# Interleaved key and value pieces in PSUM, partition maxima by TensorE instead of GpSimd, and fills half a step apart, in a cross-attention and expert-FFN block

## The chip, the cores and the metric

One core of a Trainium2 chip runs the whole block in one launch. The metric is the device time of one execution in microseconds (us), lower is better; the spans of the profile are a little shorter than that time.

## What is computed

`x` has 8 sequences of 128 tokens with 128 features, the context 8 sequences of 77 tokens. Cut to what matters:

```
q = layernorm(x) @ wq.T ; k = ctx @ wk.T ; v = ctx @ wv.T      # 16 heads of 8 features
                                                   # heads are rows of the reshape (b, 16, s, 8)
x = x + softmax(mask(q k^T / sqrt(8))) v @ wproj.T
h = layernorm(x)
gate: sigmoid(h @ gate_w.T), best 2 of 4 groups, best 8 of 32 experts, weights summing to 2.5
x = x + sum_e weight_e * down_e(silu(gate_e h) * up_e h) + shared expert    # 32 experts, dense
```

The kernel evaluates all 32 experts on all tokens and weighs them, in two halves of 512 tokens.

## The kernel before

**Halves and pieces.** The batch is cut in two halves of four sequences. Queries, keys and values of a half are made in *pieces*, each of which fills one PSUM bank: a query piece holds 4 of the 16 feature blocks `c` (128x512), a key or value piece 6, 6 or 4 blocks of 77 rows (128x462 or 128x308). There are 20 pieces; in order, k0 (pieces 0 to 2), first of v0 (3), q0 (4 to 7), rest of v0 (8, 9), then for the second half k1 (10 to 12), q1 (13 to 16), v1 (17 to 19). `FIRST` is 10. Below, k1a, k1b, k1c are 10 to 12, q1a to q1d 13 to 16, v1a to v1c 17 to 19.

**What a piece costs.** TensorE computes it (`project`, fp32, four 32-row groups for each block), ScalarE scales it by a power of two and writes the fp16 high half to `high` (`high_half`, L435), VectorE computes the low half from PSUM and `high` and writes it into `KF`, `VF` or `QF` (`low_half`, L726). `KF` and `VF` are laid out with the 16 blocks innermost (`(r c)`: row, then block), while the bank holds block after block (`(c r)`), so that one key or value element goes to every 32nd byte.

**Scaling.** The power of two comes from the largest absolute value of the weights and of the context. VectorE reduces each partition (`magnitudes`, `amax` 128x4); GpSimd takes the maximum over the 128 partitions and gives it to all of them (`partition_all_reduce`, L345, `aall`); VectorE makes `fac` and `flow` of it (`factors`), on which every `high_half` and `low_half` waits. Expert weights have the same at L374 (`wmax` from ScalarE, L453, to `wall`), used by `weight_factors` and by the fp16 split of the weights on ScalarE (`wh`, L398) and GpSimd (L354, L359).

**Attention.** 16 steps `t`, 8 a half, each two heads of four sequences. A step is: `scores(t+3)` on TensorE (L904, L905); `shift` on VectorE (row maximum L560, difference `Sm` L561, frees the scores' banks); two exponentials on ScalarE (`exps`, `Ph` fp16 L391 and `P32` L392); low half `Pl` on GpSimd (L370); `turn` on TensorE (transposes, L921); their copies to `PT` (L483 on ScalarE, L333 on VectorE for t < 3 and then on ScalarE); `weigh` (L936); `divide` (L574 to L577). Each engine has its own list, written out by hand, and works it through in order; a semaphore wait holds up all that stands behind it.

**Fills.** The second half's pieces are made between the steps of the first. The table `FILL` gives the place: key `t` is at the end of step `t` on TensorE, key `t - 0.5` ahead of its `turn`. VectorE does the low half of a fill at `t` in step t+1 ahead of `shift`, and that of `t - 0.5` behind `shift`. All fills use bank 7 (`MISC`), so each waits until the low half of the one before is written. `x` turns the normalised rows of the second half, and `v0` and `v1` turn its values.

**After attention.** The output of a half goes through DRAM (L315, L317) to be laid out anew once its eight `divide` are done; `post` then does the projection, the second norm, the gate. The rest is the FFN: 34 units of `up`, `routing` and `down` (L1020 to L1044).

Of the kernel before, what the change touches and what calls it, by code (L numbers as in the profile page):

```python
# [13 lines left out]
P = 128  # L14
# [32 lines left out]
HEADROOM = 16384.0  # L47

# [19 lines left out]
def block_kernel(nc, x, ctxT, wattn, gwT, gbias, eg, eu, ed, cf32, cbf16, cf16, csel, out):  # L68
# [3 lines left out]
    with ExitStack() as ctx:  # L72
# [27 lines left out]
        wall = sb("wall", [P, 2])  # L100
# [92 lines left out]
        wall_ready = sem("wall_ready")  # L193
# [10 lines left out]
        aall_ready = sem("aall_ready")  # L204
# [47 lines left out]
        def piece_of(i):  # L252
# [20 lines left out]
        FILL = {0: FIRST, 0.5: FIRST + 1, 1: FIRST + 2, 1.5: "x", 2: FIRST + 3, 2.5: FIRST + 4, 3: FIRST + 5, 4: FIRST + 6,  # L273
                4.5: FIRST + 7, 5: FIRST + 8, 6: FIRST + 9, 6.5: "v0", 7: "v1"}
# [12 lines left out]
        def _(sp):  # L287
# [5 lines left out]
            sp.dma_start(cf[:, :], cf32).then_inc(s_cf, 16)  # L293
# [42 lines left out]
        def _(pool):  # L336
            nc.gpsimd.memset(KZ[:, :].rearrange("p f g n -> p (f g n)").bitcast(F32), 0.0).then_inc(kz_zero, 1)
# [25 lines left out]
            for t in range(NT):  # L363
# [19 lines left out]
        def _(act):  # L383
# [38 lines left out]
            act.dma_start(wat[:, :, :], wattn).then_inc(s_ctx, 16)  # L422
            def widen(kind, blocks, sign):
# [84 lines left out]
        def _(v):  # L508
# [73 lines left out]

            def weight_factors():

                v.wait_ge(wall_ready, 1)
                link(nc.vector.tensor_scalar(wpow[:, :], wall[:, :], 2.0 ** -60, None, ALU.max))
# [174 lines left out]
            def filled(at):  # L761
# [6 lines left out]
                elif what:  # L768
# [345 lines left out]
```

## Time and profile before

| | |
|---|---|
| median of 3 runs | 218.5 us (216.25 to 219.04) |
| the profiled execution: time | 217.92 us |
| its span | 216.1 us |
| mean granted TensorE clock | 0.874 of full speed |
| busy: TensorE, VectorE, ScalarE, GpSimd | 73%, 71%, 44%, 21% of the span |

The profile is one execution; 1.8 us of its time lie outside the span. The profile names TensorE's matmuls PE and its weight loads PEld, VectorE DVE, ScalarE ACT, GpSimd POOL and SyncE SP; L12 is line 12. A fp32 matmul has two records.

### The profile page before, as it was taken

What the parts mean: (1) busy time and instruction counts of PE and PEld (TensorE: products, weight loads), DVE (VectorE), ACT (ScalarE), POOL (GpSimd) and SP (SyncE); (2) the same over time, 40 slices, a digit from 0 to 9 for tenths busy, and PEclk for the clock granted to TensorE, in tenths of its full rate; (3) what the DMA queues carried; (4) which work ended last, traced back from release to release, by engine and by line L of the source; (5) the groups of instructions that cost most, each with busy time, mean ns of one, the idle gap of its engine ahead of it and who ended that gap; (6) DMA issues with size and microseconds to landing.
All of it is one profiled execution on the core that took longest, in us unless ns stands there. A gap on an engine that the chain in (4) does not pass through costs nothing.

```text
span 216.1 us, 4794 instructions
## 1 busy us (share of the span) xinstructions
PE 158.4 (73%) x1940; PEld 121.9 (56%) x1940; DVE 154.1 (71%) x374; ACT 96.2 (44%) x145; POOL 46.1 (21%) x41
## 2 busy tenths in 40 slices
PE   0820564734797487597646579999999999999992
PEld 0810563524586376486536537776766667666761
DVE  0408989997876767999874985887699666655661
ACT  2302266581428949789543262224732432223220
POOL 8000000420050962659829100000000000000000
PEclk9995589695569969889955599999999999999999
DMA  6920047000020000002000012000000010000001
GB/s 191 360 109 0 3 78 270 0 3 0 3 58 5 0 3 3 0 36 66 5 0 0 0 52 49 3 2 0 5 0 0 0 52 0 0 0 5 0 0 49
DMA packets 4950, 7.60 MB, mean 35 GB/s; under 512 B 2912, under 2 KB 3168, under 8 KB 4544
## 3 DMA queue, kind: packets, MB, share of 16 engines
q1 hardware_dynamic: 4480, 6.46, 9.5%
q10 hardware_dynamic: 448, 0.84, 1.5%
q8 instruction: 15, 0.25, 0.4%
q14 instruction: 7, 0.06, 0.1%
HBM read 5.61 MB, written 1.05 MB: 31 GB/s over the span
## 4 chain that ended last, share of the span: by engine, by line
PE 49%; DVE 28%; issue 11%; ACT 5%; DMA 5%; ACTq 0%; POOL 0%
PE ps L1044 14%; PE ps L1022 6%; PE ps L1021 6%; PE ps L1020 6%; PE ps L858 5%; DVE KF L726 4%; PE ps L1033 3%; PE ps L921 3%; DVE mx L560 2%; DVE VF L726 2%; DVE Sm L561 2%; ACT high L435 2%; DMA wat<-wattn 2%; DMA CT<-od 2%; DVE xn L545 2%
## 5 line engine op out<-in xcount | busy, mean ns | idle before, releaser
L498 ACT ACTIVATE sg<-ps,winv 128x512 f32<-128x512 f32 x34 | 23.4, 688 | 50.7 <-PE ps L1022 50.6
L1044 PEld LDWEIGHTS ps<-eds,hw 128*128 128x128 f32 x272 | 35.4, 192 | 6.2 <-DVE hw L831 1.6
L823 DVE SCALAR_TENSOR_TENSOR h<-ps,winv,sg 128x512 f32<-128x512 f32 x32 | 24.0, 749 | 19.2 <-ACT sg L498 19.1
L1044 PE MATMUL ps<-eds,hw 128*128 128x128 f32 x272 | 36.3, 276 | 0.5 <-DVE hw L831 0.5
L370 POOL TENSOR_TENSOR Pl<-P,Ph 128x616 f16<-128x616 f32 x16 | 21.7, 1358 | 49.2 <-ACT P L392 40.8
L858 PE MATMUL ps<-ctx_sb,wpad 128*32 128x77 f32 x512 | 14.9, 293 | 15.2 <-DVE KF L726 7.1
L1020 PE MATMUL ps<-xh,wh 128*128 128x512 f16 x68 | 26.0, 382 | 0.0
L1021 PE MATMUL ps<-xl,wh 128*128 128x512 f16 x68 | 25.9, 381 | 0.0
L1022 PE MATMUL ps<-xh,wl 128*128 128x512 f16 x68 | 25.8, 379 | 0.0
L435 ACT ACTIVATE high<-ps,fac 128x462 f16<-128x462 f32 (+2 forms) x20 | 12.4, 634 | 30.0 <-PE ps L858 15.3
L831 DVE TENSOR_TENSOR hw<-h,ps 128x512 f32<-128x512 f32 x32 | 21.9, 685 | 1.1 <-PE ps L1033 0.3
L858 PEld LDWEIGHTS ps<-ctx_sb,wpad 128*32 128x32 f32 x512 | 13.1, 147 | 16.2 <-DVE KF L726 7.5
L391 ACT ACTIVATE Ph<-Sm,bias,escale 128x616 f16<-128x616 f32 x16 | 14.4, 901 | 7.9 <-DVE Sm L561 7.9
L483 ACT COPY PT<-ps 77x512 f32<-77x512 f32 x16 | 9.3, 578 | 13.6 <-PE ps L921 13.6
L392 ACT ACTIVATE P<-Sm,bias,escale 128x616 f32<-128x616 f32 x16 | 14.3, 895 | 0.0
L904 PE MATMUL ps<-cb 128*128 128x308 bf16 x32 | 10.4, 335 | 5.0 <-issue 3.4
L921 PE MATMUL ps<-ch,Ph 128*77 128x128 f16 x128 | 12.9, 259 | 1.4 <-ACT PT L333 1.4
L726 DVE SCALAR_TENSOR_TENSOR VF<-ps,flow,high 128x462 f16<-128x462 f32 (+1 forms) x6 | 11.7, 2011 | 2.2 <-ACT high L435 2.2
L561 DVE TENSOR_TENSOR Sm<-ps,mx 128x616 f32<-128x616 f32 x16 | 12.8, 799 | 0.5
L560 DVE TENSOR_REDUCE mx<-ps 128x8 f32<-128x616 f32 x16 | 12.4, 775 | 1.0 <-PE ps L905 1.0
L936 PE MATMUL ps<-VV,PT 77*128 77x17 f16 x256 | 9.2, 173 | 5.2 <-DVE On L577 5.2
L858 PE MATMUL ps<-xnT,wpad 128*32 128x128 f32 x256 | 10.1, 321 | 3.8 <-ACT xnT L463 2.2
(119 smaller groups left out, 268.1 us busy)
## 6 DMA issues: line engine op xcount, KB each, us to landing
egu<-eg SPq DMA_DIRECT2D x1, 1088.0 KB, 6.4
egu<-eu SPq DMA_DIRECT2D x1, 1088.0 KB, 8.5
eds<-ed SPq DMA_DIRECT2D x1, 1088.0 KB, 6.5
KZ<-KF SPq DMA_DIRECT2D x8, 77.0 KB, 2.1
x_sb<-x SPq DMA_DIRECT2D x4, 128.0 KB, 4.1
od<-On SPq DMA_DIRECT2D x2, 256.0 KB, 2.0
CT<-od SPq DMA_DIRECT2D x2, 256.0 KB
sel<-csel SPq DMA_DIRECT2D x1, 384.0 KB, 4.4
```

The costliest lines, as they stand in the source:

```text
L370: nc.gpsimd.tensor_tensor(Pl[:, t % BUF], P32[:, t % BUF], Ph[:, t % BUF], ALU.subtract)\
L498: nc.scalar.activation(sg[:, n % 2], ps[:, n % 2, :], ACT.Silu, scale=winv[:, 0:1]).then_inc(silu_ready, 1)
L561: nc.vector.tensor_tensor(Sm[:, t % BUF], sc, m.unsqueeze(3).broadcast_to([P, CB, CH, SKV]), ALU.subtract).then_inc(scores_used, 1)
L726: nc.vector.scalar_tensor_tensor(out=dst, in0=src, scalar=flow[:, KIND[kind]:KIND[kind] + 1], in1=tmp, op0=ALU.mult, op1=ALU.subtract).the ...
L823: i = nc.vector.scalar_tensor_tensor(out=up_dst[:, m % 2], in0=ps[:, 2 + m % 2, :], scalar=winv[:, 1:2], in1=sg[:, m % 2], op0=ALU.mult, o ...
L831: i = nc.vector.tensor_tensor(hw[:, m % 2], h1[:, m % 2], ps[:, 4 + m % 2, :], ALU.mult)
L858: last = mm(o, wpad[:, KIND[kind], c], src, start=True, stop=True)
L921: last = nc.tensor.transpose(ps[0:SKV, 4 + part, 64 * q:64 * (q + 1)].bitcast(F16), src[:, t % BUF, q // CH, q % CH, :], ch[:, :])
L1020: mm(o, w, xh[:, hf], start=True, stop=False)
L1021: mm(o, w, xl[:, hf], start=False, stop=False)
L1022: mm(o, wlo, xh[:, hf], start=False, stop=True).then_inc(ready, 1)
L1044: last = mm(ps[:, 6, P * r:P * (r + 1)], hw[:, n % 2, P * r:P * (r + 1)], eds[:, at], start=(at == 0 and r == 0), stop=(at == UNITS - 1 an ...
```

## The change

Three things. (1) Key and value pieces stand in PSUM row by row with the blocks innermost (`(r c)`): TensorE writes 77 results 24 bytes apart (16 in a piece of four blocks) instead of next to each other, and ScalarE and VectorE walk the bank from front to back; VectorE's writes to `KF` and `VF` are then 77 runs of 12 bytes (8), a run every 32 bytes. (2) Both maxima over partitions go by TensorE: a transpose of `amax` to 4x128 in PSUM, a maximum and a product with an identity on VectorE (`peaks`), a matmul with ones (`peaks_to_all`); `aall` is copied from there by VectorE, and `factors` now goes beside the first norm's steps. No custom instruction is left on GpSimd. The one for the expert weights is turned ahead of step 0; its second half is a fill of its own, `"p"`, at 0, followed by `weight_factors` on VectorE. The load of `cf` (identity and small tables) goes from SP's queue to ScalarE's, behind `wat`. (3) `FILL` has the keys at 0.5, 1, 1.5, the rows at 2, and the queries at 2.5, 3, 3.5, 4 (before: keys 0, 0.5, 1; rows 1.5; queries 2, 2.5, 3, 4); what stands at 4.5 and later is as it was.

```diff
-            src = ps[:, bank, 0:SKV * n].rearrange("p (c r) -> p c r", c=n)
-            tmp = high[:, i % RING, 0:SKV * n].rearrange("p (c r) -> p c r", c=n)
+            src = ps[:, bank, 0:SKV * n].rearrange("p (r c) -> p r c", c=n)
+            tmp = high[:, i % RING, 0:SKV * n].rearrange("p (r c) -> p r c", c=n)
             dst = KF if kind == "k" else VF
-            return kind, src, tmp, dst[:, hf].rearrange("p (r c) -> p c r", c=C)[:, first:first + n]
+            return kind, src, tmp, dst[:, hf].rearrange("p (r c) -> p r c", c=C)[:, :, first:first + n]
...
-        FILL = {0: FIRST, 0.5: FIRST + 1, 1: FIRST + 2, 1.5: "x", 2: FIRST + 3, 2.5: FIRST + 4, 3: FIRST + 5, 4: FIRST + 6,
-                4.5: FIRST + 7, 5: FIRST + 8, 6: FIRST + 9, 6.5: "v0", 7: "v1"}
+        FILL = {0: "p", 0.5: FIRST, 1: FIRST + 1, 1.5: FIRST + 2, 2: "x", 2.5: FIRST + 3, 3: FIRST + 4, 3.5: FIRST + 5,
+                4: FIRST + 6, 4.5: FIRST + 7, 5: FIRST + 8, 6: FIRST + 9, 6.5: "v0", 7: "v1"}
...
-            nc.gpsimd.partition_all_reduce(aall[:, :], amax[:, :], P, bass.bass_isa.ReduceOp.max).then_inc(aall_ready, 1)
...
+            def peaks(k, bank, n):
+                v.wait_ge(peaks_turned, k + 1)
+                link(nc.vector.tensor_reduce(peak[0:n, k:k + 1], ps[0:n, bank, PEAK:PEAK + P], axis=AX.X, op=ALU.max))
+                v.wait_ge(s_cf, 16)
+                nc.vector.tensor_scalar(pdiag[0:n, k, 0:n], identf[0:n, 0:n], peak[0:n, k:k + 1], None, ALU.mult)\
+                    .then_inc(peaks_ready, 1)
...
+            peaks(0, 6, 4)
             some_of(rows, 3)
-            all_of(factors())
+            beside(factors(), rows)
             all_of(rows)
...
             all_of(shift(2))
+            peaks(1, MISC, 2)
...
                         else:
+                            o = o[:, 0:SKV * n].rearrange("p (r c) -> p r c", c=n)[:, :, c - first]
                             src = ctx_sb[:, hf, SKV * g:SKV * (g + 1)]
...
+            def peaks_over_rows(k, bank, src, n):
+                pe.wait_ge(s_cf, 16)
+                nc.tensor.transpose(ps[0:n, bank, PEAK:PEAK + P], src, identf).then_inc(peaks_turned, 1)
+
+            def peaks_to_all(k, bank, n):
+                pe.wait_ge(ones_set, 1)
+                pe.wait_ge(peaks_ready, k + 1)
+                mm(ps[:, bank, PEAK + P:PEAK + P + n], ones[0:n, :], pdiag[0:n, k, 0:n], start=True, stop=True)\
+                    .then_inc(peaks_spread, 1)
...
                     if what == FIRST:
                         pe.wait_ge(piece_ready, FIRST)
+                        pe.wait_ge(wfac_ready, 1)
...
-            for i in range(3):
-                project(i)
+            project(0)
+            pe.wait_ge(amax_ready, 2)
+            peaks_over_rows(0, 6, amax[:, :], 4)
+            project(1)
+            peaks_to_all(0, 6, 4)
+            project(2)
...
             scores(2)
+            pe.wait_ge(wmax_ready, 2)
+            peaks_over_rows(1, MISC, wmax[:, :], 2)
             for t in range(NT):
```

**TensorE at the head.** Before, from the start of the program to the first query piece (`L858` is `project`, `L863` the rows turned):

```order
L858 MATMUL ps<-ctx_sb,wpad 32x77 [waits wpad_ready,s_ctx]
L858 MATMUL ps<-ctx_sb,wpad 32x77 x63
L858 MATMUL ps<-ctx_sb,wpad 32x77 [waits wpad_ready]
L858 MATMUL ps<-ctx_sb,wpad 32x77 x23
L863 MATMUL ps<-cf,xn 128x128 [waits xn_ready,s_cf]
```

The same place now:

```order
L872 MATMUL ps<-ctx_sb,wpad 32x77 [waits wpad_ready,s_ctx]
L872 MATMUL ps<-ctx_sb,wpad 32x77 x23
L877 MATMUL ps<-cf,amax 4x128 [waits s_cf,amax_ready]
L872 MATMUL ps<-ctx_sb,wpad 32x77 x24
L882 MATMUL ps<-pdiag,ones 128x4 [waits peaks_ready,ones_set]
L872 MATMUL ps<-ctx_sb,wpad 32x77 x16
L872 MATMUL ps<-ctx_sb,wpad 32x77 [waits wpad_ready]
L872 MATMUL ps<-ctx_sb,wpad 32x77 x23
L887 MATMUL ps<-cf,xn 128x128 [waits xn_ready,aall_ready]
```

The transpose of the maxima stands behind piece 0 and the matmul that spreads them behind piece 1; pieces 1 to 3 wait behind both.

**VectorE from the end of step 0 (the copy of `PT`) into step 2.** Before:

```order
L333 COPY PT<-ps 77x512 [waits pT_psum]
L726 SCALAR_TENSOR_TENSOR KF<-ps,flow,high 128x6x77 [waits piece_high]
L560 TENSOR_REDUCE mx<-ps 128x8 [waits exps_ready,scores_ready]
L561 TENSOR_TENSOR Sm<-ps,mx 128x616 [waits dve]
L726 SCALAR_TENSOR_TENSOR KF<-ps,flow,high 128x6x77 [waits piece_high]
L333 COPY PT<-ps 77x512 [waits pT_psum]
```

Now:

```order
L339 COPY PT<-ps 77x512 [waits pT_psum]
L594 TENSOR_SCALAR wpow<-ps 128x2 [waits peaks_spread]
L595 TENSOR_SCALAR wpow<-wpow 128x2 [waits dve]
L597 TENSOR_SCALAR winv<-wpow 128x2 [waits dve]
L598 RECIPROCAL wfac<-wpow 128x2
L599 TENSOR_SCALAR wfac<-wfac 128x2 [waits dve]
L560 TENSOR_REDUCE mx<-ps 128x8 [waits exps_ready,scores_ready]
L561 TENSOR_TENSOR Sm<-ps,mx 128x616 [waits dve]
L734 SCALAR_TENSOR_TENSOR KF<-ps,flow,high 128x77x6 [waits piece_high]
L339 COPY PT<-ps 77x512 [waits pT_psum]
```

The first key piece of the second half has moved behind `weight_factors` and behind the shift of step 4; the second has left this step.

**TensorE in steps 3 and 4, from q1b on.** Before, q1b (fill 2.5) ran ahead of the turn of step 3. What follows is from that turn (L921) to `scores(8)`:

```order
L921 MATMUL ps<-ch,Pl 77x128 x8
L936 MATMUL ps<-VV,PT 128x17 [waits o_ready,pT_low,pT_high]
L936 MATMUL ps<-VV,PT 128x17 x15
L858 MATMUL ps<-xnT,wpad 32x128 [waits piece_ready]
L858 MATMUL ps<-xnT,wpad 32x128 x15
L904 MATMUL ps<-cb 128x308 [waits scores_used]
L905 MATMUL ps<-KZ,QF 128x308
L904 MATMUL ps<-cb 128x308
L905 MATMUL ps<-KZ,QF 128x308
L921 MATMUL ps<-ch,Ph 77x128 [waits pT_low,pT_high,low_ready]
```

Now, from the same turn (`L931` and `L932` are the scores):

```order
L948 MATMUL ps<-ch,Pl 77x128 x8
L963 MATMUL ps<-VV,PT 128x17 [waits o_ready,pT_low,pT_high]
L963 MATMUL ps<-VV,PT 128x17 x15
L872 MATMUL ps<-xnT,wpad 32x128 [waits piece_ready]
L872 MATMUL ps<-xnT,wpad 32x128 x15
L931 MATMUL ps<-cb 128x308 [waits scores_used]
L932 MATMUL ps<-KZ,QF 128x308
L931 MATMUL ps<-cb 128x308
L932 MATMUL ps<-KZ,QF 128x308
L872 MATMUL ps<-xnT,wpad 32x128 [waits piece_ready]
L872 MATMUL ps<-xnT,wpad 32x128 x15
L948 MATMUL ps<-ch,Ph 77x128 [waits pT_low,pT_high,low_ready]
```

The piece behind the turn of step 3 was q1c and is now q1b; q1c has come ahead of the turn of step 4, and q1d stays behind it.

## Rows read from the trace of the kernel before

**Rows 1.** Stretches: us; PE, PEld, DVE, ACT, POOL busy (records); PE's clock; DMA share, GB/s.

```profile
16.00:21.30 5.30, 0.00 (x0) 0.00 (x0) 4.26 (x24) 1.59 (x3) 0.39 (x1) 0.50 0.00 0
...
129.00:216.10 87.10, 82.40 (x520) 57.21 (x520) 57.43 (x132) 26.67 (x39) 0.00 (x0) 1.00 0.04 11
```

**Rows 2.** The chain that ended last, its first 27 us: start, us, what.

```profile
5.86 0.71 DVE amax L733
6.57 9.42 issue
16.00 0.40 POOL aall L345
...
20.15 1.12 DVE xn L545 x4
21.26 2.08 DVE KF L726
...
24.07 0.48 ACT xnT L463
```

**Rows 3.** Timeline of TensorE and SyncE at the head: start, us, what.

```profile
1.96 0.58 SPq L293 DMA_DIRECT2D cf<-cf  x1
...
6.17 5.82 PE L858 MATMUL ps<-ctx_sb,wpad 128*32 128x77 f32 x176 [6.17 <-ACT wpad L426]
```

**Rows 4.** DMA issues: KB each, us from issue to landing.

```profile
cf<-cf SPq DMA_DIRECT2D x1, 73.5 KB, 4.1
```

**Rows 5.** Groups by line, shapes apart: busy us, mean ns.

```profile
L726 DVE SCALAR_TENSOR_TENSOR KF<-ps,flow,high 128x462 f16<-128x462 f32 x4 | 8.4, 2198 | 1.4 <-ACT high L435 1.4
...
L726 DVE SCALAR_TENSOR_TENSOR QF<-ps,flow,high 128x512 f16<-128x512 f32 x8 | 6.2, 771 | 3.8 <-ACT high L435 3.6
...
L726 DVE SCALAR_TENSOR_TENSOR KF<-ps,flow,high 128x308 f16<-128x308 f32 x2 | 3.2, 1618 | 0.8 <-ACT high L435 0.8
```

**Rows 6.** Timeline of GpSimd, 45 to 63 us.

```profile
45.56 1.35 POOL L370 TENSOR_TENSOR Pl<-P,Ph 128x616 f16<-128x616 f32 x1 [2.22 <-ACT P L392]
52.82 0.37 POOL L374 PARTITION_ALL_REDUCE wall<-wmax  x1 [5.92 <-issue]
60.96 2.86 POOL L370 TENSOR_TENSOR Pl<-P,Ph 128x616 f16<-128x616 f32 x2 [7.77 <-issue]
```

**Rows 7.** Timeline of VectorE and ScalarE, 38 to 52 us.

```profile
38.60 0.73 DVE L560 TENSOR_REDUCE mx<-ps 128x8 f32<-128x616 f32 x1
...
41.80 2.00 ACT L453 ACTIVATE wl<-egu 128x2176 f32<-128x2176 f32 x1
...
43.49 0.79 DVE L560 TENSOR_REDUCE mx<-ps 128x8 f32<-128x616 f32 x1
...
49.18 2.14 DVE L726 SCALAR_TENSOR_TENSOR KF<-ps,flow,high 128x462 f16<-128x462 f32 x1
```

**Rows 8.** Timeline of TensorE, 51 to 90 us.

```profile
51.37 1.77 PE L858 MATMUL ps<-ctx_sb,wpad 128*32 128x77 f32 x48 [6.40 <-DVE KF L726]
...
62.73 1.19 PE L858 MATMUL ps<-xnT,wpad 128*32 128x128 f32 x32
...
76.11 0.29 PE L904 MATMUL ps<-cb 128*128 128x308 bf16 x1 [3.36 <-issue]
...
89.04 0.49 PE L870 MATMUL ps<-ch,VF 128*77 128x64 f16 x8 [2.18 <-DVE VF L726]
```

**Rows 9.** Timeline of ScalarE, 73 to 95 us.

```profile
74.54 0.68 ACT L435 ACTIVATE high<-ps,fac 128x512 f16<-128x512 f32 x1
...
94.14 0.58 ACT L483 COPY PT<-ps 77x512 f32<-77x512 f32 x1 [1.01 <-PE ps L921]
```

**Rows 10.** The chain that ended last, 94 to 103 us.

```profile
94.93 1.00 DVE On L577
95.95 2.01 DMA od<-On
...
102.02 1.17 PE ps L948 x8
```

More of the change, by code:

```diff
@@ L47 @@
 HEADROOM = 16384.0
+PEAK = 256
 def pieces():
@@ L97, in block_kernel @@
         maskneg = cb[:, P:P + CH * SKV]
-        wall = sb("wall", [P, 2])
+        ones = sb("ones", [4, P])
+        peak = sb("peak", [4, 2])
+        pdiag = sb("pdiag", [4, 2, 4])
         wpow = sb("wpow", [P, 2])
@@ L192, in block_kernel @@
         wmax_ready = sem("wmax_ready")
-        wall_ready = sem("wall_ready")
+        ones_set = sem("ones_set")
+        peaks_turned = sem("peaks_turned")
+        peaks_ready = sem("peaks_ready")
+        peaks_spread = sem("peaks_spread")
+        aall_ready = sem("aall_ready")
         wfac_ready = sem("wfac_ready")
@@ L336, in _ @@
         def _(pool):
+            nc.gpsimd.memset(ones[:, :], 1.0).then_inc(ones_set, 1)
             nc.gpsimd.memset(KZ[:, :].rearrange("p f g n -> p (f g n)").bitcast(F32), 0.0).then_inc(kz_zero, 1)
@@ L422, in _ @@
             act.dma_start(wat[:, :, :], wattn).then_inc(s_ctx, 16)
+            act.dma_start(cf[:, :], cf32).then_inc(s_cf, 16)
             def widen(kind, blocks, sign):
@@ L581, in divide @@
                 yield
+            def peaks(k, bank, n):
[4 more added lines that the diff above has]
+                    .then_inc(peaks_ready, 1)
             def weight_factors():
[L585 to L586 removed]
+                v.wait_ge(peaks_spread, 2)
+                link(nc.vector.tensor_scalar(wpow[:, :], ps[:, MISC, PEAK + P:PEAK + P + 2], 2.0 ** -60, None, ALU.max))
                 link(nc.vector.tensor_scalar(wpow[:, :].bitcast(I32), wpow[:, :].bitcast(I32), 0x7F800000, None,
@@ L736, in factors @@
             def factors():
+                v.wait_ge(peaks_spread, 1)
+                i = nc.vector.tensor_copy(aall[:, :], ps[:, 6, PEAK + P:PEAK + P + 4])
+                i.then_inc(aall_ready, 1)
+                yield
                 v.wait_ge(aall_ready, 1)
@@ L767, in filled @@
                     nc.vector.tensor_copy(xnT[:, 1], ps[:, MISC, :]).then_inc(xnT_ready, 1)
+                elif what == "p":
+                    weight_factors()
                 elif what:
@@ L804, in _ @@
                 now[0] = t
-                if t == 2:
-                    weight_factors()
                 some_of(stage, n)
@@ L848, in project @@
                 kind, hf, first, n, bank = PIECES[i]
-                m = P if kind == "q" else SKV
                 for c in range(first, first + n):
                     for g in range(GROUPS):
-                        o = ps[QUAD * g:QUAD * (g + 1), bank, m * (c - first):m * (c - first + 1)]
+                        o = ps[QUAD * g:QUAD * (g + 1), bank]
                         if kind == "q":
-                            o = o.rearrange("p (x n) -> p x n", n=NH)
+                            o = o[:, P * (c - first):P * (c - first + 1)].rearrange("p (x n) -> p x n", n=NH)
                             src = xnT[:, hf].rearrange("p (x n) -> p x n", n=BH)[:, :, NH * g:NH * (g + 1)]
                         else:
+                            o = o[:, 0:SKV * n].rearrange("p (r c) -> p r c", c=n)[:, :, c - first]
                             src = ctx_sb[:, hf, SKV * g:SKV * (g + 1)]
@@ L883, in fill @@
                     project(what)
+                elif what == "p":
+                    peaks_to_all(1, MISC, 2)
                 elif what == "x":
```

10 lines of the change are left out of this document (1 added, 9 removed).

## The prediction

> **What bounds the kernel now.** I read the engines by stretches first. From 129 us to the end TensorE is busy 82.40 of 87.10 us at the full clock [rows 1]: the FFN is TensorE's, and the change touches nothing in it. What can move is the part ahead of it. There I followed the chain that ended last, then the timelines of each engine.
>
> At the head, the partition maxima of VectorE end at 6.57 us, and the chain shows 9.42 us in which nothing visible runs, until GpSimd's reduction of 0.40 us; `factors` and the norm follow, then `xn`, the first key low half and the copy of `xnT` [rows 2]. TensorE has its pieces 0 to 3 by then and stands still.
>
> In the middle the chain goes from fill to fill: TensorE makes a piece, ScalarE its high half, VectorE its low half, and the next piece waits for the bank. A key or value low half of 462 elements takes 2198 ns, one of 308 takes 1618, while a query's 512 take 771 [rows 5]: 4.76, 5.25 and 1.51 ns an element. TensorE waited 6.40 us for one of them at 51.37, 2.18 for another at 89.04 [rows 8].
>
> At the end of the attention the output of the first half leaves at 95.95 and is back at 102.02, where the projection begins at once [rows 10]. From there on all is one chain. So I ask how much earlier the eighth `divide` (94.93 us) comes, and let the rest follow unchanged.
>
> **The head.** Context and weights land, pieces start at 6.17; 176 records take 5.82 us [rows 3], 33 ns each. Piece 0 has 48 records, 1.6 us, so TensorE reaches the new transpose at 7.8. `cf` must be there: before it was issued at 1.96 [rows 3] and landed 4.1 us later [rows 4], at 6.1; now it is issued about as early but behind two larger loads of its queue, and I take it as there by 7.8. The transpose of 128 columns, its maximum and the small product cost no more than some 0.3 us each (VectorE's 24 small records at the head average 4.26 / 24 = 0.18 us [rows 1]): 8.7. Piece 1 (1.6 us from about 8.1) ends at 9.7, the spreading matmul and its latency give 10.0, and VectorE, done with the statistics then, copies `aall` at 10.2 instead of getting it at 16.4. That is 6.2 us. `factors` and the norm's steps were one row of dependent instructions at 0.2 us each, from 16.4 to 20.15 (3.7 us) [rows 2]; interleaved, seven pairs share a step and five steps stand alone, 2.4 us: 1.3 more. `xn` to `xnT` went through the first low half: the low half began at 21.26 and took 2.08, and the copy came at 24.07 [rows 2].
>
> What does a low half cost now? No row has runs of six. By element, an isolated one costs 4.76 ns and one in a row 1.51 [rows 5]. If the first of a run pays the one and the others the other, 77 x (4.76 + 5 x 1.51) = 0.95 us, and for runs of four 77 x (4.76 + 3 x 1.51) = 0.72 us. The bounds are 0.70 (462 at the query's rate; nothing says that it could be below) and the 2.20 of today. I take 0.95, since it is between the rows and uses both. The Trainium skill, SBUF — State Buffer, in the section on Door 1 (the DMA port swizzle), says that SBUF has lines of 16 bytes and that each access that crosses to a new one pays; the price by element in these rows agrees, and by it a run of 12 bytes pays once or, where it straddles a line, twice, 0.95 to 1.2 us. The low half then gives 1.1 us, on the chain to `xnT`. **The head gives 6.2 + 1.3 + 1.1 = 8.6 us.** Pieces 4 to 7, the keys' spreading and `scores(0)` follow as before.
>
> **From there to the second half's rows.** I keep the old clock of the trace and ask what is late. The low halves of pieces 8 and 9 get 1.2 and 0.9 us shorter, so `shift(1)`, which began at 38.60, comes some 1.3 us earlier, and ScalarE's second reduction of the weights (41.80, 2.00 us and a read of 0.2) [rows 7] ends at about 42.7. But TensorE now waits for it ahead of `scores(3)`, and VectorE behind it: `shift(3)` starts at 43.9 where it was 43.49 [rows 7]. The gain is used up. The first key fill waits also for `weight_factors`, which stands behind the norm, the first `PT` copy (old: low half behind them at 49.18 [rows 7]) and takes 0.9: TensorE starts k1a at about 50.1, near the 51.37 at which it began k1b before [rows 8]. k1a is a step late. What gives back: each key fill from then on is 1.2 (the last 0.9) us shorter, and the keys stand half a step closer together. Followed through the three lists, k1a's low half ends at 53.2 (was 51), k1b's at 57.2 (55.7), k1c's at 59.5 (59.2), and q1a starts at 62.2 against 62.73 [rows 8]. **0.5 us.**
>
> **GpSimd.** The second custom reduction blocks its queue from 46.9 to 60.96 with `Pl` of step 3 behind it: 5.92 idle, 0.37 busy, 7.77 idle [rows 6]. It looks large and I cost its removal at nothing: `Pl(3)` was ready at 60.96 + 1.36 = 62.3, and the turn of step 3, which takes it, stood behind q1a and q1b on TensorE, of which the first began at 62.73 [rows 8]. The cover is the fills; by the new times the turn comes at 63.3, so the old reduction would just hold even there, and would decide if all fills were a us shorter.
>
> **Queries half a step apart.** q1c now goes ahead of the turn of step 4, so its low half is free of the four copies and the `wh` that ScalarE does in between. q1d's high half was at 74.54 [rows 9]; by the lists it comes at 72.8 and its low half ends at 73.9, and `scores(8)`, for which TensorE waited 3.36 us to 76.11 [rows 8], goes 2.2 earlier. **1.7 us beyond the 0.5.** ScalarE (exponentials, copies, `wh` in a row) is what is late next, so two half steps do not give a whole step.
>
> **Values.** v1a and v1b hide partly behind ScalarE. v1c's low half was what `values_turned` waited for at 89.04 (2.18 us) [rows 8]; shortened by 0.9, with the time that v1a and v1b save, and with the 1.01 us for which ScalarE waited for TensorE at 94.14 [rows 9] gone, the eighth `divide` gains another **2.1 us**.
>
> Sum: 8.6 + 0.5 + 1.7 + 2.1 = 12.9 us. The profiled execution took 217.92 us, 0.6 under the median of the three, so the time is 217.9 - 12.9 = **205.0 us**. The ones of GpSimd (one more small memset) cost nothing where TensorE's first matmul waits for the loads anyway.
>
> **Rivals.**
>
> *TensorE slows at writes with a step (the other side).* No row shows TensorE writing to PSUM with a step. For no cost speaks its pace: four groups write to different partitions, so at 66 ns a matmul (two records) a partition gets 77 results in 264 ns, 3.4 ns each [rows 3], more than twice what VectorE needs for elements in a row. Against it, an isolated element costs VectorE 4.76 ns [rows 5]; at that, a piece would take 1.4 times its time. With a factor f on key and value pieces, their time on the chain is 3.2 us for pieces 0 and 1, 2.6 for 2 and 3 with 0.8 of slack, 1.5 for 8 and 9 with 0.8 of slack, and about 6.3 for k1a, k1b, k1c, v1a and v1c (48 records in 1.77 us at 51.37 [rows 8] is the largest). At f = 2 that costs 3.2 + 1.8 + 0.7 + 6.3 = 12 us: 217. The kernel is slower than before from f = 2.1 on and by over 2% from f = 2.4 (222.3 us); at VectorE's ratio of 4.76 to 1.51, 3.15, it would be 233. A gain is no case, since no row has TensorE faster for it. The Trainium skill states this rule in the same section of SBUF — State Buffer: PSUM has lines of 8 bytes, and any pattern that is not contiguous slows matmuls significantly. No run here shows it; by it the pieces' writes, 24 bytes apart, would each be a line of their own.
>
> *The new waits cost more.* Two engines stop for ScalarE's reduction, `cf` may land behind the larger loads (at 10 us it costs 2.2), and k1a waits behind the whole norm, on which GpSimd now works at the same time. Speaking for it: TensorE already waited 6.40 us there [rows 8]. If k1 ends two or three us later than I have it and `cf` is late, 209 to 211.
>
> *Runs of six cost as single elements.* Then the head loses 1.1, the keys 3.3 and the values and the rest about 3: 212.4. That the layout does not do what it says is this case.
>
> *More than forecast.* TensorE was idle from 12.0 to past 21 us [rows 2, 3] ahead of the queries and had half the clock then (0.50 [rows 1]); with 4 us of idle time it may keep the full one, which makes four query pieces shorter by up to a quarter, 1.4 us, and small slips in my favour may add 2: 200 to 201.
>
> **How the numbers follow.** Forecast (201 to 209) 0.60; more 0.08; new waits 0.12; single elements 0.08; TensorE slows 0.12, of which a third stays a gain above 2%, a third comes out even, a third slower. 2% (4.4 us, about what a measurement here tells from no change) puts the bounds at 213.5 and 222.3. Faster: 0.60 + 0.08 + 0.12 + 0.06 + 0.04 = 0.90; the same 0.07 (0.02 of single elements, 0.04 of TensorE, 0.01 rest); slower 0.03. The range of 199.5 to 213 leaves out TensorE's dear end and a little on the low side.
>
> **What would show it.** In the changed profile: `aall` copied near 10.2 us and `xnT` near 15.5 (head right); 48 records of a key piece in 1.0 to 1.8 us as before (TensorE does not slow); low halves of 462 near 0.95 us; `scores(3)` and k1a with waits of some us on ScalarE's reduction and on `weight_factors`; the eighth `divide` near 82, the projection near 89 and the FFN from there as long as before. Wrong would make it above all a slower record of the key pieces, or a first `divide` row that comes early while the return from DRAM does not.

## The result, and the profile after

The changed kernel takes 204.17 us, the median of four runs (203.37 to 204.94), against 217.39 us for the kernel before in the same comparison (216.25 to 219.04): a ratio of 0.9386 [0.9295, 0.9477]. In a second comparison, six runs of the changed kernel had a median of 204.95 us, a ratio of 0.9432 [0.9391, 0.9473]. The forecast was 205.0 us. The ratios leave disturbed runs out and the medians do not, which matters for one kernel below (`f_layout`), where two of four runs count and the ratio is used. The profiled execution took 204.87 us, with a span of 203.1 us and a mean granted clock of 0.899 (before 0.874).

I read it in the order of the prediction. First the chain that ended last, from TensorE's first piece to the first query piece (start, us, what); it answers to [rows 2]:

```profile
6.36 1.77 PE ps L872 x48
8.12 0.32 PE ps L877
...
8.46 0.29 DVE peak L586
...
8.78 0.22 DVE pdiag L588
...
10.31 0.04 DVE aall L747
...
12.88 1.11 DVE xn L545 x4
14.00 0.62 DVE KF L734
...
14.70 0.56 ACT high L435
15.26 0.57 ACT xnT L463
...
15.96 5.35 PE ps L872 x128
```

No idle stretch stands ahead of `aall` any more. It is copied at 10.31 us instead of being reduced at 16.00, and `xnT` starts at 15.26 instead of 24.07. The query pieces begin at 15.96, where they began at 24.69: 8.7 us.

The low halves and the pieces, grouped by line with shapes apart (busy us, mean ns), which answer to [rows 5]:

```profile
L872 PE MATMUL ps<-ctx_sb,wpad 128*32 128x77 f32 x512 | 13.9, 274 | 11.7 <-ACT wpad L426 6.4 <-DVE wfac L599 4.1 <-DVE KF L734 0.9
...
L734 DVE SCALAR_TENSOR_TENSOR QF<-ps,flow,high 128x512 f16<-128x512 f32 x8 | 6.0, 751 | 7.2 <-ACT high L435 6.9
...
L734 DVE SCALAR_TENSOR_TENSOR KF<-ps,flow,high 128x462 f16<-128x462 f32 x4 | 2.7, 693 | 2.6 <-ACT high L435 2.6
...
L734 DVE SCALAR_TENSOR_TENSOR KF<-ps,flow,high 128x308 f16<-128x308 f32 x2 | 1.1, 526 | 0.0
```

A key piece of 462 elements takes 693 ns instead of 2198, which is 1.50 ns an element, the rate of the queries. The first row is TensorE, which now writes with a step.

The middle on TensorE, from the transpose of the weights' maxima to the projection (start, us, what, idle time and its releaser), which answers to [rows 8]:

```profile
32.82 0.37 PE L877 MATMUL ps<-cf,wmax 128*2 128x128 f32 x1 [3.94 <-ACT wl L453]
...
41.13 1.77 PE L872 MATMUL ps<-ctx_sb,wpad 128*32 128x77 f32 x48 [4.05 <-DVE wfac L599]
...
52.03 1.08 PE L872 MATMUL ps<-xnT,wpad 128*32 128x128 f32 x32 [0.54 <-DVE xnT L779]
...
63.88 0.42 PE L931 MATMUL ps<-cb 128*128 128x308 bf16 x1 [2.19 <-issue]
...
65.00 1.77 PE L872 MATMUL ps<-ctx_sb,wpad 128*32 128x77 f32 x48
...
71.67 0.74 PE L872 MATMUL ps<-ctx_sb,wpad 128*32 128x77 f32 x32 [0.46 <-DVE VF L734]
...
75.73 0.49 PE L894 MATMUL ps<-ch,VF 128*77 128x64 f16 x8 [2.68 <-DVE VF L734]
```

The 6.40 us of waiting ahead of the second key piece of the second half (for the bank) have gone, and two other waits stand ahead of the first one, 3.94 us for ScalarE's reduction of the weights and 4.05 us for the factors made of it. q1a starts at 52.03 instead of 62.73, `scores(8)` at 63.88 instead of 76.11. The wait ahead of the turn of the values is still there, 2.68 us where it was 2.18.

The chain where the output leaves, against [rows 10]:

```profile
81.96 0.65 DVE On L577
82.62 2.01 DMA od<-On
84.65 4.48 DMA CT<-od
89.17 1.17 PE ps L975 x8
```

The eighth `divide` comes 12.97 us earlier (94.93 to 81.96) and the projection 12.85 (102.02 to 89.17). From there to the end of the span it is 113.9 us, before 114.1: all of the gain is made ahead of `divide`, and none is lost behind it.

| | before | after | earlier by | forecast |
|---|---|---|---|---|
| `aall` | 16.4 | 10.3 | 6.1 | 6.2 |
| first query piece | 24.69 | 15.96 | 8.7 | 8.6 |
| q1a | 62.73 | 52.03 | 10.7 | 9.1 |
| `scores(8)` | 76.11 | 63.88 | 12.2 | 10.8 |
| eighth `divide` | 94.93 | 81.96 | 13.0 | 12.9 |

### The profile page after: what moved, and what is told of

It reads as the page before. It is cut to its first block, busy times and chain, and to the rows that moved or that the text cites. A ratio compares the mean times of both kernels' runs of the same rounds, so it can differ in the third digit from the quotient of the medians.

```text
span 203.1 us, 4810 instructions
## 1 busy us (share of the span) xinstructions
PE 155.6 (77%) x1946; PEld 118.9 (59%) x1946; DVE 141.4 (70%) x379; ACT 96.5 (48%) x145; POOL 45.5 (22%) x40
## 4 chain that ended last, share of the span: by engine, by line
PE 54%; DVE 23%; ACT 9%; issue 6%; DMA 5%; ACTq 0%; DVEq 0%
PE ps L1077 15%; PE ps L872 8%; PE ps L1055 7%; PE ps L1054 7%; PE ps L1053 7%; PE ps L1066 3%; ACT high L435 2%; DVE mx L560 2%; DVE xn L545 2%; PE ps L948 2%; DMA CT<-od 2%; DMA wat<-wattn 2%; DVE Sm L561 2%; ACT wh L397 2%; DVE QF L734 1%
## 5 line engine op out<-in xcount | busy, mean ns | idle before, releaser
L872 PE MATMUL ps<-ctx_sb,wpad 128*32 128x77 f32 x512 | 13.9, 274 | 11.7 <-ACT wpad L426 6.4
L872 PEld LDWEIGHTS ps<-ctx_sb,wpad 128*32 128x32 f32 x512 | 11.8, 135 | 13.3 <-DMA wat<-wattn 6.3
L561 DVE TENSOR_TENSOR Sm<-ps,mx 128x616 f32<-128x616 f32 x16 | 12.8, 799 | 0.5
L931 PE MATMUL ps<-cb 128*128 128x308 bf16 x32 | 10.0, 325 | 3.8 <-issue 3.8
L1066 PE MATMUL ps<-Sm,sel 96*128 96x512 bf16 x32 | 12.2, 381 | 0.7 <-ACT Sm L418 0.7
L948 PEld LDWEIGHTS ps<-ch,Ph 128*77 128x77 f16 x128 | 10.4, 141 | 3.4 <-issue 3.0
```

The costliest lines, as they stand in the source:

```text
L561: nc.vector.tensor_tensor(Sm[:, t % BUF], sc, m.unsqueeze(3).broadcast_to([P, CB, CH, SKV]), ALU.subtract).then_inc(scores_used, 1)
L872: last = mm(o, wpad[:, KIND[kind], c], src, start=True, stop=True)
L948: last = nc.tensor.transpose(ps[0:SKV, 4 + part, 64 * q:64 * (q + 1)].bitcast(F16), src[:, t % BUF, q // CH, q % CH, :], ch[:, :])
L1066: mm(ps[:, 4 + n % 2, :], sel[:, u], W3T[:, hf], start=True, stop=True).then_inc(wb_psum, 1)
```

## The experiments

Three questions were open: what each part of the change is worth, whether TensorE's steps cost anything and why the runs cost less than forecast, and whether the waits for the second maxima give back what the half steps earn. Twelve kernels ran (one of them the changed kernel again, `ctl_after`), in three comparisons with the kernel before at 217.29, 217.64 and 218.31 us.

### The layout alone

Undone in the changed kernel (`u_layout`):

```diff
-            src = ps[:, bank, 0:SKV * n].rearrange("p (r c) -> p r c", c=n)
+            src = ps[:, bank, 0:SKV * n].rearrange("p (c r) -> p c r", c=n)
```

and the same for `tmp`, `dst` and TensorE's output.

> The changed kernel with the layout alone undone: TensorE writes key and value pieces block after block again, and VectorE's low halves scatter single elements. First theory (the low halves stand on the chain): each low half of 462 goes from 0.69 back to about 2.2 us, and 1.5 us at the head, about 2 around pieces 8 and 9 (ScalarE's reduction comes later, and TensorE waits for it), 4 for the three key fills and 1.5 to 2 for the values come back: 8 to 9.5 us, about 213 us. Rival (VectorE is hidden behind ScalarE and TensorE, and the maxima carried the gain): under 4 us. Both layouts also show whether TensorE's matmuls cost more with a step of 24 bytes: if so, the 48 records of a key piece are shorter here than in the changed kernel.

Measured: 213.48 us, ratio 0.986 [0.9804, 0.9917]; 8.5 to 9.3 us more than the changed kernel by the medians (204.95 and 204.17), as expected. The same groups of lines in it:

```profile
L872 PE MATMUL ps<-ctx_sb,wpad 128*32 128x77 f32 x512 | 15.6, 295 | 12.9 <-ACT wpad L426 6.9 <-DVE wfac L599 2.6 <-DVE KF L734 2.5
...
L734 DVE SCALAR_TENSOR_TENSOR KF<-ps,flow,high 128x462 f16<-128x462 f32 x4 | 8.5, 2216 | 2.6 <-ACT high L435 2.6
```

VectorE pays 2216 ns for the old order. TensorE does not pay for the new one: its mean is 274 ns with the step and 295 without. The mean mixes the two clocks; at one level the pieces are equal. 48 records take 1.77 us at half clock in both kernels (65.00 in the changed one, 71.88 here), and 80 records take 1.54 in both at full clock (24.07 and 26.73). At full clock 48 records of this kernel stand nowhere by themselves, but the kernel before has the old order too (v1b, before and changed):

```profile
81.49 1.01 PE L858 MATMUL ps<-ctx_sb,wpad 128*32 128x77 f32 x48 [0.81 <-DVE VF L726]
```

```profile
68.28 1.01 PE L872 MATMUL ps<-ctx_sb,wpad 128*32 128x77 f32 x48
```

The Trainium skill, SBUF — State Buffer, in the section on Door 1 (the DMA port swizzle), says that any PSUM pattern that is not contiguous slows matmuls significantly. For fp32 results written 24 bytes apart these rows show no slowing at all, and the measurement decides.

Done alone in the kernel before (`f_layout`; TensorE's output, `src`, `tmp` and `dst` as in the change, nothing else):

> The kernel before with the interleaved layout of key and value pieces alone. First theory (low halves on the chain): 8 to 10 us shorter, about 208.5 us, as its undoing cost 8.5. Rival (in the old order part of it is covered, by GpSimd's second reduction above all): 5 to 6 us. TensorE's 48 records of a key piece take 1.0 us at the full clock and 1.8 at half, as before.

Measured: a median of 209.72 us, ratio 0.9531 [0.9432, 0.9631]. By the ratio that is 208.1 us, a gain of 10.2, and of 8 to 12.4 by the interval. Undoing it costs 9.3 to 10.3 us by the ratios, so the two agree.

### What a run of writes costs

`probe_runs` adds eleven instructions of VectorE at the very end, the low half's operation with destinations of other shapes. Its time (208.03 us, one run) says nothing, since work was added.

```diff
+PROBES = [(1, 16, 72), (1, 8, 144), (1, 4, 288), (1, 2, 432), (2, 16, 72), (3, 16, 72), ...]   # run, step, runs
+            for run, step, rows in PROBES:
+                probe(run, step, rows)
```

> The changed kernel with eleven more of VectorE's low-half instructions at its end, into a buffer that is no longer used: from PSUM and fp16 to fp16 in runs of 1, 1, 1, 1, 2, 3, 4, 6, 2, 6, 1 elements, a run every 32, 16, 8, 4, 32, 32, 32, 32, 8, 32, 32 bytes, with 72, 144, 288, 432, 72, 72, 72, 72, 216, 36, 36 runs. The time as a whole is longer by their sum and says nothing. First theory (the first element of a run costs 4.8 ns, the others 1.5, which missed the low halves of the changed kernel by a quarter: 0.69 us in place of 0.95): it is falling already. Second (the cost is by the element only if the innermost dimension is strided: any run of two or more goes at the full rate of about 1.2 to 1.5 ns): runs of 2 take no more an element than runs of 6, and single elements about 4.5 ns at any distance. Third (the cost is by the 16- or 32-byte line touched): single elements 4 bytes apart cost much less each than 32 bytes apart.

Measured, each as its own instruction (ns min/median/max, start, form), for 72 and 36 single elements 32 bytes apart, 72 pairs 32 bytes apart, and 72 runs of six 32 bytes apart:

```profile
L861 DVE SCALAR_TENSOR_TENSOR KF<-ps,flow,high x1: 510/510/510, 198.9 to 198.9; 128x72 f16<-128x72 f32 x1
```

```profile
L861 DVE SCALAR_TENSOR_TENSOR KF<-ps,flow,high x1: 369/369/369, 205.4 to 205.4; 128x36 f16<-128x36 f32 x1
```

```profile
L861 DVE SCALAR_TENSOR_TENSOR KF<-ps,flow,high x1: 368/368/368, 202.0 to 202.0; 128x144 f16<-128x144 f32 x1
```

```profile
L861 DVE SCALAR_TENSOR_TENSOR KF<-ps,flow,high x1: 669/669/669, 203.5 to 203.5; 128x432 f16<-128x432 f32 x1
```

72 pairs are quicker than 72 single elements. From 36 to 72 singles the time rises by 141 ns, so a single costs (510 - 369) / 36 = 3.9 ns above some 0.23 us for the instruction; a pair costs (368 - 228) / 72 = 1.9 ns, and in runs of six an element costs 1.0 ns. My rule in the prediction, that the first of a run pays and the others do not, is not what happens. The rest of the list, worked out in the same way:

| run | bytes from run to run | ns for one run |
|---|---|---|
| 1 | 32 | 3.9 |
| 1 | 16 | 4.3 |
| 1 | 8 | 2.2 |
| 1 | 4 | 1.1 |
| 2 | 32 | 1.9 |
| 3 | 32 | 4.1 |
| 4 | 32 | 4.0 |
| 6 | 32 | 6.1 |

Runs of 2, 4 and 6 cost the full rate; a run of three costs as much as one of four. With 0.23 us for the instruction this gives 0.70 us for 77 runs of six and 0.54 for 77 of four, and the changed kernel has 0.69 and 0.53. For single elements it gives 2.03 us for 462, where the kernel before has 2.20; that rest is not explained. The Trainium skill has a line of 16 bytes in the same section, and wants two accesses in one for the full rate. Singles 16 and 32 bytes apart (one to a line, 3.9 to 4.3 ns) and pairs (two to a line, 1.0 ns each) agree with that. Singles 8 bytes apart are also two to a line and still take 2.2 ns each, so the line alone does not give the price.

### The head's maxima

Put back on GpSimd (`u_head`), with `factors` still beside the norm:

```diff
+            pool.wait_ge(amax_ready, 2)
+            nc.gpsimd.partition_all_reduce(aall[:, :], amax[:, :], P, bass.bass_isa.ReduceOp.max).then_inc(aall_ready, 1)
...
-            peaks(0, 6, 4)
```

> The changed kernel with the maximum over partitions at the head done by GpSimd again (the one for the expert weights stays with TensorE, the interleaving of the factors with the norm stays). First theory: aall comes at about 16.4 us in place of 10.2 and all behind it shifts by that, 6.0 to 6.5 us, about 210.5 us. Rival (the later waits for ScalarE's reduction take part of the shift up): 3 to 4 us.

Measured: 207.28 us, ratio 0.955 [0.9479, 0.9621]; only 2.3 to 3.1 us more. Done alone in the kernel before (`f_head`), with `factors` beside the norm:

> The kernel before with the head's maximum over partitions alone done by TensorE (with the interleaved factors and the load of cf on ScalarE's queue); layout, fills and the second maximum stay old. First theory (what the head wins arrives whole at the end): aall at about 10.3 to 11 us in place of 16.4, xn 7 us earlier, the whole 6 to 7 us shorter, about 211 us. Rival (as undoing it cost only about 2.5 us, GpSimd's reduction is often done by 14 us): 3 to 4 us shorter than the kernel before, 214 us, while the profile of the kernel before shows aall at 16.4.

Measured: 212.07 us, ratio 0.9712 [0.9669, 0.9755], a gain of 6.2 us. `u_head` cost less than either of its two expectations. The two answers differ. One reason lies in the edits: `f_head` has the interleaving of `factors` too, forecast at 1.3 us, which `u_head` leaves in place. The trace of `u_head` shows two more. Its GpSimd and its TensorE (start, us, what, idle before):

```profile
13.76 0.39 POOL L352 PARTITION_ALL_REDUCE aall<-amax  x1 [7.86 <-issue]
```

```profile
67.78 0.29 PE L930 MATMUL ps<-cb 128*128 128x308 bf16 x1 [2.19 <-issue]
...
68.41 1.01 PE L871 MATMUL ps<-ctx_sb,wpad 128*32 128x77 f32 x48
```

The wait ahead of the custom instruction is not a fixed price: GpSimd stood idle for 7.86 us here, and for 10.22 in the kernel before (up to 16.00; the 9.42 of [rows 2] count only from the end of VectorE's maxima). So `aall` comes at 14.19, 3.9 us late and not 6. Then `scores(8)` and v1a are at full clock, where the changed kernel has both at half (0.42 and 1.77 us, above). The four score records and v1a take 0.49 + 0.76 us less there. So the delay is 3.9 us up to `scores(8)` and 2.5 us where the output leaves (85.10 against 82.62).

In `b_warm` the kernel before runs a dummy of the same instruction first:

```diff
+            nc.gpsimd.partition_all_reduce(idle[:, 1], idle[:, 0], P, bass.bass_isa.ReduceOp.max).then_inc(warm, 1)
```

> The kernel before with one more reduction over partitions at the very start of GpSimd's program, on 8 zeros, ahead of the clearing of KZ. Theory (the 9.4 us between amax and aall are the loading of the custom instruction's code, which begins only when GpSimd reaches it at 5.8 us): the loading moves to the front, the real reduction starts right behind the clearing of KZ and VV, aall at 11 to 14 us, the whole 2 to 5 us shorter. Rival (the time belongs to the reduction itself): aall at 16 us or later still, since the clearing now comes behind a first one; not shorter.

Measured: 216.62 us, ratio 0.9937 [0.9883, 0.9991]: 1.7 us less, just under the 2 to 5 that I expected and near the noise. GpSimd's head in it, and its last custom instruction, for the expert weights:

```profile
8.29 0.39 POOL L341 PARTITION_ALL_REDUCE idle<-idle  x1 [7.46 <-issue]
8.73 4.21 POOL L343 MEMSET KZ<- 128x4928 f32 x1
...
13.15 0.63 POOL L347 MEMSET VV<- 77x128 f16 x1
13.44 0.35 POOL L351 PARTITION_ALL_REDUCE aall<-amax  x1
...
51.09 0.37 POOL L380 PARTITION_ALL_REDUCE wall<-wmax  x1 [5.91 <-issue]
```

The first call of the kind waits 7.46 us with its data long there, the second, behind `memset` instructions alone, waits for nothing, and the third, behind `Pl` of step 2, waits 5.91 us again. So the wait is not for the data, and the first call does not pay for all later ones. Paid first it is partly hidden, but 4.7 us of `memset` then stand behind it, and `aall` is 2.6 us earlier (13.84) instead of 6. So a part of the head's gain is one of placing and not of the engine; reordering the `memset` was not tried.

`u_serial` has `factors` in a row ahead of the norm again:

```diff
-            beside(factors(), rows)
+            all_of(factors())
```

> The changed kernel with the factors computed in a row ahead of the norm's steps, as before, in place of interleaved with them. First theory: xn comes 1.0 to 1.3 us later and the factors 0.2 us earlier; the first query piece waits for xn, so the whole is 1.0 to 1.3 us longer, ratio about 1.005 to 1.006 against the changed kernel. Rival: ScalarE's first high halves gain what the norm loses, no difference.

Measured: 208.00 us, ratio 0.9594 [0.9541, 0.9647]; 3.0 to 3.8 us more, where I expected 1.0 to 1.3. The steps themselves: `xn` starts at 14.81 in it and at 13.01 in `ctl_after`. Of that 0.54 is a later `aall` (TensorE's second piece took 1.77 us in `u_serial` and 1.40 in `ctl_after`), so 1.3 us is the row of steps, as forecast. The query pieces start 1.84 later, the output leaves 2.3 later (85.15 against 82.87), and the span ends 3.1 later. What makes 3 us of 1.8 is not settled.

### The second maxima and the half steps

The changed kernel with the second reduction back on GpSimd behind `Pl` of step 2 and the old `FILL` (`pool_second`); it is also the kernel before with the layout and the head alone:

```diff
+                if t == 2:
+                    pool.wait_ge(wmax_ready, 2)
+                    nc.gpsimd.partition_all_reduce(wall[:, :], wmax[:, :], P, bass.bass_isa.ReduceOp.max).then_inc(wall_ready, 1)
...
+        FILL = {0: FIRST, 0.5: FIRST + 1, 1: FIRST + 2, 1.5: "x", 2: FIRST + 3, 2.5: FIRST + 4, 3: FIRST + 5, 4: FIRST + 6,
```

> The changed kernel with the second maximum done by GpSimd in step 2 as before, the factors in step 2 and the fills as before (keys from 0, fourth query at 4); the first maximum and the layout stay new. It differs from late_peaks only in who does the second maximum. My prediction costed GpSimd's reduction at nothing, covered by the fills, but said that it decides once the fills are a microsecond shorter. Theory: with low halves 1.5 us shorter the cover is gone, and the turn of step 3 waits for GpSimd's low part, 2 to 5 us longer than late_peaks, 207 to 210 us. Rival (still hidden): equal to late_peaks, 205 us.

Measured: 203.45 us, ratio 0.937 [0.9332, 0.9409]. I expected a loss; there is none, and beside the changed kernel, which had 0.9432 [0.9391, 0.9473] on the same chip, rather a gain of 1.5 us, though the two intervals overlap. Its GpSimd and its TensorE:

```profile
41.65 0.37 POOL L379 PARTITION_ALL_REDUCE wall<-wmax  x1 [5.51 <-issue]
48.96 2.83 POOL L375 TENSOR_TENSOR Pl<-P,Ph 128x616 f16<-128x616 f32 x2 [6.94 <-issue]
```

```profile
47.41 1.08 PE L877 MATMUL ps<-xnT,wpad 128*32 128x128 f32 x32 [0.20 <-DVE xnT L785]
...
51.10 1.08 PE L877 MATMUL ps<-xnT,wpad 128*32 128x128 f32 x32 [1.98 <-DVE QF L740]
52.11 0.64 PE L950 MATMUL ps<-ch,Ph 128*77 128x128 f16 x8
```

GpSimd is blocked for 12.8 us again (5.51 + 0.37 + 6.94). The second row holds `Pl` of steps 3 and 4, 1.35 us or a little more each, so that of step 3 ends at about 50.3, and the turn that takes it would start at 52.11 in any case, behind q1b. The cover still holds, with 1.8 us to spare: the fills got shorter, but the reduction came earlier as well (41.65 instead of 52.82). And q1a starts at 47.41, 4.6 us earlier than at 52.03: that is what the two waits of the changed kernel (3.94 and 4.05 us) and the half step by which its keys stand later cost together. By `scores(8)` only 2.4 us of it are left (61.44 against 63.88); here `scores(8)` waits 3.36 us behind q1d, and in the changed kernel 2.19.

`late_peaks` keeps the second maxima on TensorE but behind the turns of steps 0 and 1, with `weight_factors` in step 2 and no fill waiting for them; `FILL` is the old one:

```diff
                 turn(t)
+                if t == 0:
+                    pe.wait_ge(wmax_ready, 2)
+                    peaks_over_rows(1, 6, wmax[:, :], 2)
+                if t == 1:
+                    peaks_to_all(1, 6, 2)
```

> The changed kernel with the weights' maximum moved off the path: its transpose behind the turn of step 0 and its matmul ahead of the weigh of step 0, both in bank 6, the factors in step 2, and the fills as before the change (keys 0, 0.5, 1, rows 1.5, queries 2, 2.5, 3, 4), so that neither TensorE nor the first key fill waits for ScalarE's reduction. In the changed kernel these waits stand with 3.94 and 4.05 us. First theory (they are on the chain): 3 to 5 us shorter, about 200 us. Rival (ScalarE and the half step of the queries decide): under 1 us, or longer, since the queries stand as before.

Measured: 205.03 us, ratio 0.9483 [0.9418, 0.9548]: no gain over the changed kernel, and my expectation fell. The waits are gone (the turned rows are made at 47.08), but `scores(8)` starts at 62.52 after 3.37 us of waiting, since q1d is again a whole step behind q1c. Why it stays behind `pool_second`, which has the same fills but ran in another comparison, is not settled: in the profiles the output leaves at 81.09 and 80.75.

`late_q35` adds q1d at 3.5:

> The kernel with the weights' maximum off the path (late_peaks), with the fourth query piece at 3.5 in place of 4, that is, queries at 2, 2.5, 3, 3.5. First theory (what was won at the keys was lost because the fourth query's high half stands behind the copies and wh of step 4 on ScalarE; there scores(8) waited 3.37 us): 2 to 3 us shorter than late_peaks and the changed kernel, about 202 us. Rival (the other waits of the steps 5 to 7 take it up): under 1 us.

Measured: 203.66 us, ratio 0.9351 [0.931, 0.9391]: 1.3 us less than the changed kernel on the same chip, where I expected 2 to 3. `late_all` has the values half a step apart too:

```diff
+        FILL = {0: FIRST, 0.5: FIRST + 1, 1: FIRST + 2, 1.5: "x", 2: FIRST + 3, 2.5: FIRST + 4, 3: FIRST + 5, 3.5: FIRST + 6,
+                4: FIRST + 7, 4.5: FIRST + 8, 5: FIRST + 9, 5.5: "v0", 6: "v1"}
```

> As late_q35, and the values half a step apart too: v1 at 4, 4.5 and 5, the turned values at 5.5 and 6 (before 4.5, 5, 6, 6.5 and 7). First theory (ScalarE is the bound from step 4 to step 8 and the fills only leave holes in its row of work): 1 to 2.5 us shorter than late_q35, about 200.5 us. Rival: the value pieces now stand between the engines at the busiest steps, no gain or up to 1 us longer.

Measured: 202.51 us, ratio 0.9304 [0.9263, 0.9346], the lowest of all: 2.4 us less than the changed kernel on the same chip, with intervals that do not touch. Its values:

```profile
68.06 0.74 PE L874 MATMUL ps<-ctx_sb,wpad 128*32 128x77 f32 x32
...
71.00 0.74 PE L896 MATMUL ps<-ch,VF 128*77 128x64 f16 x8 [1.55 <-DVE VF L734]
...
73.73 0.72 PE L896 MATMUL ps<-ch,VF 128*77 128x64 f16 x8
```

Both turns of the values are started by 73.73, against 77.86 in the changed kernel. The changed kernel itself ran in this comparison:

> The changed kernel itself, as control beside the three others on this chip: 204 to 205 us. The earlier runs raised a question that its profile answers too: all four kernels run with each other had aall 0.7 to 1.0 us later than the first profile of the changed kernel (10.9 to 11.2 us against 10.2). If that is this chip, the same shows here; if it is the kernels, it does not.

Measured: 204.95 us, as given above. `aall` came at 10.35, as in the first profile, while `late_q35` had it at 11.06 on the same chip, so the chip does not explain the difference. The kernels do not either: `probe_runs` is the changed kernel up to there and had it at 10.69. The late ones had TensorE's second piece in 1.77 us, the early ones in 1.32 to 1.40.

## Why the prediction was right, and where it was not

The forecast of 205.0 us is 0.8 above the one median and at the other. It is right in the head and in the mechanism of the layout. Two of the four terms were off, by 1.5 and by 1.4 us in opposite directions, and one size rested on a wrong rule. That the sum came out within 1 us is in part luck: the two errors cancelled.

**The head (8.6 forecast, 8.7 measured).** It holds step by step: `cf` was there, TensorE reached the transpose at 8.1 (forecast 7.8), `aall` came at 10.3 (10.2), seven paired steps and five single ones put `xn` at 12.88, and `xnT` at 15.26 (15.5). Alone (`f_head`), maxima and interleaving were 7.5 us of the forecast: its first query piece is 7.05 us earlier (17.64) and its projection 7.0 (95.02), but the whole kernel only 6.2. The rest is lost behind the projection: the last 87 us are as long as before, and the stretch from the projection up to them takes 27.98 us instead of 26.98, with a granted clock of 0.63 against 0.68. What lowered it was not traced.

**The low half (0.95 forecast, 0.69 measured).** The step that failed is "If the first of a run pays the one and the others the other", and with it the term for a key piece's low half, which was sized at 0.95 us. The probe shows nothing paid at the start of a run of 2, 4 or 6. The measured value is the lower bound of the working, the query's rate. The size of the error is 0.26 us for each key or value piece of 462.

**From there to q1a (0.5 forecast, 2.0 measured).** k1a went where I had it, 41.13 us (forecast 41.5), and the waits are the ones named: ScalarE's reduction, then `weight_factors`. The rest came faster: from k1a to q1a it took 10.9 us where I had 12.1. Three key fills that are cheaper by 0.26, 0.26 and 0.19 us make 0.7 us of that 1.2. The rest is about what the clock gave: I had kept the old one, and k1c's 32 records took 0.74 us where they took 1.25 (granted clock 1.00 at 48.3 us, before 0.50 at 56). The four query pieces of the head and what follows up to `scores(0)` took 0.4 less.

**GpSimd at nothing.** Right, and tested: `pool_second` shows the second reduction hidden with 1.8 us to spare. That it "would decide if all fills were a us shorter" did not come true, as the reduction moved earlier together with the fills. And the term had another half that I did not count against it. Taking the reduction away gained nothing, while what replaced it stands on TensorE's and VectorE's lists, and q1a starts 4.6 us later than without it and with the old fills.

**Queries half a step apart (1.7 forecast, 1.5 measured).** q1a to `scores(8)` took 11.85 us where it took 13.38. As a step it came near. As a part of the change, together with the waits that came with it, it earns nothing: 203.45 us without both, 204.95 with both. The parts that make the time are the layout (8.5 to 10.3 us) and the head (2.3 to 6.2, by what it is removed from or added to). They do not simply add up: alone they gain 10.2 and 6.2 us, together (`pool_second`) 14.2.

**Values (2.1 forecast, 0.75 measured).** This is the largest shortfall. From `scores(8)` to the eighth `divide` it took 18.82 us and now takes 18.08. The step that failed is "v1c's low half was what `values_turned` waited for ...; shortened by 0.9, with the time that v1a and v1b save". The low half is shorter by 1.0 us, and v1c is made 1.6 us earlier after `scores(8)` (7.79 us instead of 9.38), but its high half comes only 0.1 earlier. ScalarE of the changed kernel from 70 to 76 us:

```profile
70.78 0.89 ACT L390 ACTIVATE Ph<-Sm,bias,escale 128x616 f16<-128x616 f32 x1
71.57 0.89 ACT L391 ACTIVATE P<-Sm,bias,escale 128x616 f32<-128x616 f32 x1
72.36 0.57 ACT L483 COPY PT<-ps 77x512 f32<-77x512 f32 x1
72.83 0.58 ACT L339 COPY PT<-ps 77x512 f32<-77x512 f32 x1
73.30 1.40 ACT L397 ACTIVATE wh<-egu,wfac 128x544 f16<-128x544 f32 x2
74.59 0.51 ACT L435 ACTIVATE high<-ps,fac 128x308 f16<-128x308 f32 x1
```

Not one of these waits. v1c was ready at 71.67 + 0.74 = 72.4 us, and its high half stood behind two copies and two `wh` until 74.59, 10.7 us after `scores(8)`; before it was 10.8. What v1a and v1b saved was spent in ScalarE's list. I had named that list as the limit for the queries and did not ask the same of the values. The clock took a part too: v1a had 1.77 us before and after, but the four score records ahead of it now run at half, 0.5 us. And the 1.01 us that ScalarE waited at 94.14 [rows 9] was not gone; the row for it now says 1.35:

```profile
81.16 0.58 ACT L483 COPY PT<-ps 77x512 f32<-77x512 f32 x1 [1.35 <-PE ps L948]
```

**The rivals.** TensorE slowed by its step: dead, by equal pieces at equal clock. Runs of six as single elements: dead, 693 ns. New waits cost more: k1a started where the forecast had it. More than forecast: its reason, the full clock for the head's query pieces, did not come about in the changed kernel; the clock granted from 16 to 21.3 us was 0.69, and they took 5.3 us. It did in `late_peaks` and `late_q35` (last section).

## What to carry to other kernels

Before an edit is priced by the instruction that it shortens, look at what stands ahead of its input on the other engine's list: v1c's low half became three times as fast, and the wait behind it stayed, because ScalarE had two copies and two conversions of weights to do first. A part of a change that takes work off an engine which nobody waited for can still cost by the waits that it puts on busy lists (q1a 4.6 us later here, and no gain in the whole), so price the replacement and not only the removal. When VectorE writes fp16 with gaps from fp32 in PSUM, two elements side by side already give the full rate, and TensorE can be asked to deliver them so at no cost seen here.

## What the runs showed of the hardware

Pairs of fp16 elements 32 bytes apart cost 1.9 ns a pair, single ones 3.9 ns, and a run of three 4.1. I had taken every run to pay once.

GpSimd stood idle for 7.46, 7.86, 9.30 and 10.22 us ahead of its first custom instruction at the head of four kernels (`b_warm`, `u_head`, `f_layout`, before). In the middle it stood idle for 5.5 to 5.9 us ahead of one in five kernels, and the ordinary instruction right behind it then waited 6.9 to 7.8 us. One call directly after `memset` instructions that followed another waited for nothing.

TensorE's clock for the same 128 records of the first query pieces differed between kernels with the same instructions ahead of them. In the changed kernel they took 5.31 us, and in `late_peaks` (the rows below) and `late_q35` 3.70:

```profile
14.81 0.63 PE L889 MATMUL ps<-cf,xn 128*128 128x128 f32 x4 [2.49 <-DVE xn L545]
16.64 3.70 PE L874 MATMUL ps<-xnT,wpad 128*32 128x128 f32 x128 [1.19 <-ACT xnT L463]
```

The idle time ahead does not order them: TensorE had stood still for 2.49 us ahead of the turned rows here, for 2.67 in the changed kernel, and for 2.09 in `u_layout`, where the records took 5.52. Nor does the program: `probe_runs`, the same as the changed kernel up to there, took 6.24 us, at a granted clock of 0.58 where the changed kernel had 0.69 and `late_peaks` 1.00. What decides was not settled. Profiles that agree in the program can thus differ by 0.9 us at the head alone, so single profiles of this kernel are compared row by row and not by their ends.
